# The queue engine stores a node group's rows first in its step, the row blocks are loaded two steps behind the store instead of three, and part of the preparation moves from VectorE to ScalarE

## What was changed

`LAG_WIN`, the lag at which the row blocks are loaded, goes from 9 to 8, and with it every lag behind it (`LAG_OUT` from 16 to 15). In SyncE's step the store of rows comes first, not last. In the preparation ScalarE makes many of the copies that VectorE made, 16 of the one-hot columns (in four portions, one ahead of the steps and one in each of steps 0 to 2), two scalings and the copies of the turned scalars; the split of the biases is done on one partition each for its three parts; some of VectorE's instructions change places; the histogram is one step later (`HIST` 3), and TensorE no longer waits for the whole preparation before step 0. The diff is cut to its core:

```diff
 LAG_Q, LAG_SCAN, LAG_MEAN, LAG_VAR, LAG_STD, LAG_TT, LAG_STORE = 1, 2, 3, 3, 4, 5, 6
-LAG_WIN = LAG_STORE + READY + 1
+LAG_WIN = LAG_STORE + READY
 LAG_X, LAG_OH, LAG_XS, LAG_Y, LAG_SUM, LAG_NORM, LAG_OUT = (LAG_WIN + 1, LAG_WIN + 1, LAG_WIN + 2, LAG_WIN + 3, LAG_WIN + 4,
                                                             LAG_WIN + 5, LAG_WIN + 7)
-HIST = 2
+HIST = 3
+ACT_DIGITS = (4, 4, 4, 4)
...
                 def step(i):
                     if i.value is None:
                         tables(i)
+                    t = i.back(LAG_STORE)
+                    if t.within(NG):
+                        after(sp, row_done, t)
+                        after(sp, packed, t)
+                        sp.dma_start(dram(rows_d, t.number * (G * ROW), [[ROW, P], [P * ROW, K], [1, ROW]]),
+                                     R[t.slot][:, :, :]).then_inc(c_stored[t.slot], 16)
                     t = i.back(LAG_WIN)
                     if t.within(NG):
...
-                    t = i.back(LAG_STORE)
-                    if t.within(NG):
-                        after(sp, row_done, t)
-                        after(sp, packed, t)
-                        sp.dma_start(dram(rows_d, t.number * (G * ROW), [[ROW, P], [P * ROW, K], [1, ROW]]),
-                                     R[t.slot][:, :, :]).then_inc(c_stored[t.slot], 16)
-
...
-                each(V.tensor_copy(W11[:, 0:F], WPRE[:, 0, :]))
-                each(V.tensor_copy(W11[:, F:P], WPRE[:, 0, :]))
-                each(V.tensor_copy(W33[:, 0:F], WPRE[:, 2, :]))
-                each(V.tensor_copy(W33[:, F:P], WPRE[:, 2, :]))
-                link(V.tensor_copy(bpost_b[:, :], bpost_c[:, :].broadcast_to([F, P])))
-                mark(weights_doubled)
+                dve.wait_ge(s_d, seen[0])
...
-                dve.wait_ge(weights_turned, 1)
-                each(V.tensor_copy(WPT[0], pT[0:F, 0, 0:3 * P].rearrange("p (a b) -> p a b", a=3)))
-                each(V.tensor_copy(WPT[1], pT[0:F, 1, 0:3 * P].rearrange("p (a b) -> p a b", a=3)))
-                each(V.tensor_copy(WP0T[:, :], pN[0:F, 0, 0:F]))
-                for h in range(2):
-                    each(V.tensor_copy(WET[:, h * F:h * F + F], pN[0:F, 0, F:2 * F]))
-                    link(V.tensor_copy(LM[:, h * F:h * F + F], pN[:, 0, 2 * F:3 * F]))
-                link(V.memset(LF[:, :], 0.0))
-                link(V.tensor_copy(LF[0:F, :], LM[0:F, :]))
-                mark(turned_copied)
...
+                dve.wait_ge(folded_copied, 1)
+                V.tensor_tensor(WN1[0:F, :], pN[0:F, 0, 0:F], ident_c[:, :], ALU.add).then_inc(folded_copied, 1)
                 dve.wait_ge(logs_done, 1)
                 link(V.tensor_tensor(tmp[:, :], log_deg[:, :], ends[:, :], ALU.mult))
                 link(V.reduce_sum(log_sum[0:NG, :], tmp[:, :], axis=AX.X))
                 mark(logs_summed)
-                dve.wait_ge(weights_folded, 1)
-                for u in range(3):
-                    each(V.tensor_copy(RF[:, u, :], pT[:, 0, 2 * u * F:(2 * u + 1) * F]))
-                    link(V.tensor_copy(RMp[:, u, :], pT[:, 0, (2 * u + 1) * F:(2 * u + 2) * F]))
-                each(V.tensor_copy(RM[0:F, :, :], RMp[0:F, :, :]))
-                each(V.tensor_scalar(RM[F:P, :, :], RMp[F:P, :, :], -1.0, None, ALU.mult))
-                each(V.tensor_tensor(WN1[0:F, :], pN[0:F, 0, 0:F], ident_c[:, :], ALU.add))
-                each(V.tensor_copy(QW[0:F, 0:F], WPRE[:, 1, :]))
-                each(V.tensor_scalar(QW[0:F, F:P], WPRE[:, 1, :], -1.0, None, ALU.mult))
-                each(V.tensor_copy(QW[F:P, 0:F], pN[F:P, 0, F:2 * F]))
-                each(V.tensor_scalar(QW[F:P, F:P], pN[F:P, 0, F:2 * F], -1.0, None, ALU.mult))
-                link(V.tensor_tensor(q_bias[:, :], pN[:, 0, 2 * F:2 * F + 1], bpre_c[:, :], ALU.add))
-                each(V.memset(LFq[F:P, :], 0.0))
-                each(V.tensor_copy(LMq[:, :], q_bias[:, :].broadcast_to([P, 3])))
-                link(V.tensor_copy(LFq[0:F, :], q_bias[0:F, :].broadcast_to([F, 3])))
-                mark(folded_copied)
+                link(V.reciprocal(tmp[:, :], log_deg[:, :]))
+                mark(scalars_inverse)
                 dve.wait_ge(avg_done, 1)
-                link(V.tensor_scalar(avg[:, 0:1], pX[:, 0:1], 1.0 / N, None, ALU.mult))
+                link(V.tensor_scalar(avg[:, 0:1], pY[:, 0:1], 1.0 / N, None, ALU.mult))
...
-                link(V.tensor_scalar(split_acc[:, :, :], split_hi[:, :, :], ident[0:3, 0:1], None, ALU.mult))
-                link(V.scalar_tensor_tensor(split_in[:, :, :], split_mid[:, :, :], ident[0:3, 1:2], split_acc[:, :, :], ALU.mult, ALU.add))
-                link(V.tensor_copy(split_lo[:, :, :], split_r2[:, :, :]))
-                link(V.scalar_tensor_tensor(bias3[:, :, :], split_lo[:, :, :], ident[0:3, 2:3], split_in[:, :, :], ALU.mult, ALU.add))
+                link(V.tensor_copy(bias3[64:65, :, :], split_r2[:, :, :]))
                 mark(biases_split)
...
-                        each(V.tensor_scalar(esc[:, 0, :], log_deg[:, :], avg[0:NG, 1:2], None, ALU.mult))
-                        link(V.tensor_scalar(esc[:, 1, :], tmp[:, :], avg[0:NG, 0:1], None, ALU.mult))
-                        mark(scalars_made)
-                    if n == 2:
-                        dve.wait_ge(scalars_turned, 1)
-                        for c in range(3):
-                            from_ = (pT[:, 0, :], pT[:, 1, :], pN[:, 0, :])[c]
-                            each(V.tensor_copy(esc_t[:, :, :, c + 1], from_[:, 0:K * NG].rearrange("p (k g) -> p g k", k=K)))
-                        dve.wait_ge(s_d, seen[0])
-                        mark(scalars_copied)
-                    if n == 1:
-                        for b in range(TB // 2, TB):
-                            each(V.tensor_scalar(oh_b[:, :, b, :], tb_b[:, :].rearrange("p (i c) -> p i c", c=TC), float(b), None, ALU.is_equal))
...
-                pe.wait_ge(logs_summed, 1)
-                mm(pX[:, 0:1], ones[0:NG, :], log_sum[0:NG, :], start=True, stop=True).then_inc(avg_done, 1)
-                pe.wait_ge(folded_copied, 1)
+                pe.wait_ge(folded_copied, 2)
...
-                pe.wait_ge(prep_done, 1)
+                pe.wait_ge(logs_summed, 1)
+                mm(pY[:, 0:1], ones[0:NG, :], log_sum[0:NG, :], start=True, stop=True).then_inc(avg_done, 1)
 
                 def windows(i):
 
                     if i.number == HIST:
 
                         pe.wait_ge(digits_made, 2)
+                        pe.wait_ge(digit_near, TB // 2)
...
+                act.wait_ge(s_w, 16 * 10)
+                pair = lambda ap: ap.unsqueeze(1).broadcast_to([F, 2, F])
+                A(W11[:, :].rearrange("p (h f) -> p h f", h=2), pair(WPRE[:, 0, :]), ACT.Copy)
+                A(W33.rearrange("p (h f) -> p h f", h=2), pair(WPRE[:, 2, :]), ACT.Copy)
+                A(bpost_b[:, :], bpost_c[:, :].broadcast_to([F, P]), ACT.Copy)
+                A(QW[0:F, 0:F], WPRE[:, 1, :], ACT.Copy)
+                A(QW[0:F, F:P], WPRE[:, 1, :], ACT.Copy, scale=-1.0).then_inc(weights_doubled, 1)
+                act.wait_ge(weights_turned, 1)
+                A(WPT[0], pT[0:F, 0, 0:3 * P].rearrange("p (a b) -> p a b", a=3), ACT.Copy)
+                A(WPT[1], pT[0:F, 1, 0:3 * P].rearrange("p (a b) -> p a b", a=3), ACT.Copy)
+                A(WP0T[:, :], pN[0:F, 0, 0:F], ACT.Copy)
+                A(WET[:, :].rearrange("p (h f) -> p h f", h=2), pair(pN[0:F, 0, F:2 * F]), ACT.Copy)
+                A(LM.rearrange("p (h f) -> p h f", h=2), pN[:, 0, 2 * F:3 * F].unsqueeze(1).broadcast_to([P, 2, F]), ACT.Copy)
+                act.wait_ge(weights_centred, 1)
+                A(LF[0:F, :].rearrange("p (h f) -> p h f", h=2), pair(pN[0:F, 0, 2 * F:3 * F]), ACT.Copy).then_inc(turned_copied, 1)
                 act.wait_ge(degrees_made, 1)
                 A(log_deg[:, :], deg[:, :], ACT.Ln, bias=1.0).then_inc(logs_done, 1)
-                act.wait_ge(prep_done, 1)
+                act.wait_ge(weights_folded, 1)
+                folded = pT[:, 0, 0:6 * F].rearrange("p (u t f) -> p u t f", t=2, f=F)
+                A(QW[F:P, 0:F], pN[F:P, 0, F:2 * F], ACT.Copy)
+                A(QW[F:P, F:P], pN[F:P, 0, F:2 * F], ACT.Copy, scale=-1.0)
+                A(LMq[:, :], pN[:, 0, 2 * F:2 * F + 1].broadcast_to([P, 3]), ACT.Identity, bias=bpre_c[:, :])
+                A(LFq[0:F, :], pN[0:F, 0, 2 * F:2 * F + 1].broadcast_to([F, 3]), ACT.Identity, bias=bpre_c[0:F, :])
+                A(RF[:, :, :], folded[:, :, 0, :], ACT.Copy)
+                A(RMp[:, :, :], folded[:, :, 1, :], ACT.Copy)
+                A(RM[0:F, :, :], folded[0:F, :, 1, :], ACT.Copy)
+                A(RM[F:P, :, :], folded[F:P, :, 1, :], ACT.Copy, scale=-1.0).then_inc(folded_copied, 1)
+
+                far = [0]
+
+                def digits(count):
+
+                    def distance(b):
+                        if b > 1:
+                            act.wait_ge(digit_near, b - 1)
```

(104 more changed lines are left out.)

## The program it belongs to

```python
e = edge_attr @ W_e + b_e
m = concat([x[dst], x[src], e]) @ W_pre + b_pre
# per destination node, over its edges:
mean, std, mx, mn = segment mean, std, max, min of m
avg_log = mean(log(deg + 1)); log_deg = log(max(deg, 1) + 1)
aggr = concat([mean, std, mx, mn])
out = concat([x, aggr, aggr * (log_deg / avg_log), aggr * (avg_log / log_deg)])
out = (out @ W_post + b_post) @ W_lin + b_lin
result = layernorm(x + out)
```

## Where the time went without the edit

| what | value |
|---|---|
| time, median of 3 | 848.75 us |
| the profiled execution: time, span | 847.66 us, 846.0 us |
| VectorE, TensorE, ScalarE, GpSimd busy | 93%, 87%, 83%, 56% of the span |
| VectorE busy from 27 to 60, 60 to 100, 100 to 140 us | 31.02, 35.43, 31.20 us |
| VectorE busy from 140 to 480 us, and 480 to 760 us | 332.29, 273.75 us |
| VectorE busy from 760 to 820, 820 to 846 us | 51.27, 9.90 us |
| start of ScalarE's first copy in step 0; VectorE's first scan | 42.90; 51.41 us |
| VectorE, 16 one-hot columns (3.49 us), three copies of turned scalars (1.52 and 0.86 us) | 43.23; 53.78 us |
| GpSimd, its 16 one-hot columns | 22.50 to 42.46 us |
| DMA engines busy in the steady stretch | 85 to 86% |
| store of rows, issue to landing (median) | 6.4 us |

### One profiled run, no edit

One profiled execution on the slowest core, in us unless ns is written; L12 is line 12 of the kernel. 1 busy time (PEld: TensorE's weight loads), 2 busy tenths in 40 slices (PEclk: granted clock), 3 DMA queues, 4 the chain that ended last, 5 costly groups with the idle time before them and its releaser, 6 DMA issues. The chain is left out here.

```text
span 846.0 us, 31757 instructions
## 1 busy us (share of the span) xinstructions
PE 740.0 (87%) x9961; PEld 554.5 (66%) x9962; DVE 788.3 (93%) x1346; ACT 700.9 (83%) x1669; POOL 477.4 (56%) x472
## 2 busy tenths in 40 slices
PE   1467869999999999999999999999999999999984
PEld 0345647776777767776777677677767777767763
DVE  8999969999999999999999999999999999999863
ACT  0037748999999999999999999999999999999765
POOL 7966675575567557556656655754754755640000
PEclk9878989999999999999999999999999999999998
DMA  2234588888898888878889878888898887987552
GB/s 62 73 115 120 129 196 169 191 192 174 191 208 182 199 194 181 196 178 194 191 170 201 193 174 192 184 195 184 179 198 184 191 189 173 205 185 137 95 115 53
DMA packets 290133, 142.27 MB, mean 168 GB/s; under 512 B 267808, under 2 KB 267936, under 8 KB 290084
## 3 DMA queue, kind: packets, MB, share of 16 engines
q1 hardware_dynamic: 222820, 103.15, 54.5%
q0 software_dynamic: 16464, 25.72, 14.3%
q10 hardware_dynamic: 50800, 12.80, 6.7%
HBM read 114.67 MB, written 26.89 MB: 167 GB/s over the span
## 5 line engine op out<-in xcount | busy, mean ns | idle before, releaser
L498 POOL DMA_INDIRECT XA<-in_x,idx x392 | 427.1, 1090 | 241.5 <-DMA idx<-in_src 128.4
L890 PE MATMUL pT<-RM,MM 128*64 128x192 f32 x1568 | 201.6, 335 | 5.1 <-DVE Z L791 4.9
L890 PE MATMUL pT<-RF,MU 128*64 128x192 f32 x1568 | 196.6, 328 | 0.0
L890 PEld LDWEIGHTS pT<-RM,MM 128*64 128x64 f32 x1568 | 106.0, 138 | 86.6 <-issue 75.9
L926 PE MATMUL pY<-WN,shared 128*64 128x64 f32 x3136 | 112.9, 225 | 42.6 <-ACT shared L1013 42.6
L926 PEld LDWEIGHTS pY<-WN,shared 128*64 128x64 f32 x3136 | 99.4, 138 | 56.4 <-ACT shared L1013 56.4
L934 PE MATMUL pQ<-XT,QW 128*128 128x512 f32 x196 | 113.3, 661 | 15.8 <-DVE MM L774 15.7
L774 DVE TENSOR_TENSOR_SCAN MM<-EM,MM,pQ 128x512 f32<-128x512 bf16 x98 | 124.8, 1274 | 1.2 <-ACT SQ L960 1.1
L890 PEld LDWEIGHTS pT<-RF,MU 128*64 128x64 f32 x1568 | 115.2, 138 | 14.2
L779 DVE TENSOR_TENSOR_SCAN SS<-EM,SS,SQ 128x512 f32<-128x512 bf16 x98 | 123.7, 1262 | 0.0
L1035 ACT ACTIVATE shared<-shared,rsd 128x64 f32<-128x64 f32 x392 | 104.3, 338 | 21.7 <-issue 16.9
(11 more groups left out here) (212 smaller groups left out, 997.9 us busy)
## 6 DMA issues: line engine op xcount, KB each, us to landing
EM<-mask_scratch SPq DMA_DIRECT2D x98, 512.0 KB
win_all<-row_scratch SPq DMA_DIRECT2D x784, 29.8 KB
row_scratch<-R SPq DMA_DIRECT2D x98, 136.0 KB, 6.4
XT<-in_edge_attr POOLq DMA_DIRECT2D x49, 256.0 KB, 3.9
shared_x<-in_x SPq DMA_DIRECT2D x48, 256.0 KB
out<-shared ACTq DMA_DIRECT2D x48, 256.0 KB
XA<-in_x,idx POOLq DMA_INDIRECT x392
idx<-in_src SPq DMA_DIRECT2D x25, 8.0 KB, 2.2
```

The source lines that it names most:

```text
L498: pool.indirect_dma_start(out=XA[t.slot][:, k, :], out_offset=None, in_=x[:, :], in_offset=bass.IndirectOffsetOnAxis(ap=idx[:, t.slot, k:k ...
L890: mm(T[at:at + HALF, k, 0:3 * F], of[t.slot][:, k * P + at:k * P + at + HALF], w[:, :, :].rearrange("p a b -> p (a b)"), start=(k % (K // ...
```

## Timing with the edit

The kernel needs nearly the same time, 0.36% less.

The kernel after took 846.62 us (median of 20 runs, 844.21 to 850.11), the kernel before, timed beside it, 850.12 us (20 runs, 848.24 to 854.94). The ratio is 0.9964 with a 95% interval of 0.9951 to 0.9976: 3.1 us, or 0.36%, less (the two medians by themselves lie 3.5 us apart). Timed once more in a later run, the ratio was 0.9949 (0.9926 to 0.9971). Two slow executions of that later run, of 1398.83 us after and 2485.53 us before against 844 to 856 us of all others, are in no ratio.

The account below looks back on a forecast made before the run. VectorE was taken to bound the steps (busy 606 of 620 us). Tail step 3.7, less 1.0 moved into full steps, plus 1 from the preparation made about 3.7 us saved: 845.0 us, range 838 to 850.

Parts of the forecast that it names:

- the change takes nothing from a full step: Steady steps, 140 to 760 us: VectorE, busy 606 of 620 us, bounds them and loses no work per full step.
- one step fewer is run at the tail, worth 3.7 us less 1: Tail: one step fewer saves 3.67 us, while about 1 us of its VectorE work moves into full steps.
- 16 us less of VectorE's preparation are given back at step 11, but for 0 to 2 us: Preparation: VectorE's 16 us less are mostly lost waiting for row blocks at step 11; 0 to 2 us remain.
- the blocks have about 5 us of slack in the steady stretch: Steady steps: row blocks issued from 402.3 to 406.3 us, wanted at 411.1, leave some 5 us for landing.

## Afterwards

### Why the prediction came out right, by steps that were partly wrong

The change lets SyncE store a group's rows first in its step, loads the row blocks (eight loads of stored rows for each group of nodes) two steps behind the store in place of three, and moves part of the preparation from VectorE to ScalarE. The forecast was 845.0 us, 3.75 us less than the 848.75 us measured then; the time was 846.62 us against 850.12 us side by side, 3.1 us less by the ratio of the two (3.5 us by the medians). The total came close by luck: the full steps, put at nothing, gave 2.3 us, and made up for a step fewer at the tail that did not pay and for a start that came later, not earlier.

**The main cause of the measured gain is a shorter full step, 7.622 to 7.628 us in place of 7.659 (two traces of each kernel), which saves 2.3 us over 79 steps; a part may come from the tail; the shorter preparation gives at most 0.3 us.** A scan is VectorE's instruction that opens its work on a group, and there are 98. Over two traces of each kernel, the 19th scan comes 1.6 us later after the change (means 183.3 for 181.7 us), the 79 steps from it to the last scan take 2.3 us less (602.8 for 605.1), the steps from there to the last rows 0.2 us less, and from the last rows to the end it is 1.2 us less (38.0 for 39.2). The sum is -2.2 us, the difference of the mean spans (847.5 and 845.3); the timings have 3.1.

*Forecast: the change takes nothing from a full step.* This was the step that failed first. The traces put what the step lost at one place, VectorE's multiplication of x and the reciprocal ahead of it (from the start of the reciprocal to the start of the instruction behind the multiplication 1.083 and 1.044 us, means of 240 to 720 us). In the code the multiplication waits for ScalarE's copy of the picked rows: before the change that copy ended 0.08 us ahead of the multiplication's start, after it 0.21 to 0.22 us ahead, so before it the copy came just in time or a little late. TensorE's granted clock was 1.00 in that stretch in both kernels.

Two parts of the change shorten the step. One is a detail of the diff: the bias that TensorE adds in each step was laid on a 65-row operand in place of three rows. With three rows TensorE's loads of that operand had 0.28 us of idle time in front of them in each step, with 65 rows 0.06 us. This part alone, on the kernel before, gave steps of 7.620 us, the whole of the difference. The other is the new lag and order, which alone gave 7.640 us, half of it, with the idle time still 0.28 us. Both together give no more than the first: all six traces with 65 rows have steps of 7.617 to 7.628 us. With the three-row bias put back alone, the kernel after had steps of 7.641 us and took 848.12 us in place of 846.18 on the same chip (means 848.4 and 846.2 us, with a standard error of 0.7 for the difference), so about half of the gain of 4 us measured there hangs on the bias form. I had read this operand as part of the preparation, where it is made, and not of the step, where it is used 98 times. By that form alone the time did not fall (ratios 1.0010, and 0.9991 in a second variant in which VectorE's one-hot columns also waited), because the head and the tail gave back the 2.5 to 3.3 us that the 79 steps saved; so it is shown as a shorter step, and as a shorter time only together with the new order. Why the load of three rows starts later, and why the new order shortens a step of three rows, isn't settled.

*Forecast: one step fewer is run at the tail, worth 3.7 us less 1.* Wrong. The tail's length is set by SyncE, not by VectorE's steps: when the last rows are stored, three groups of eight block loads are still to be issued, 17.1 to 17.2 us in both traces after the change and in one before, 19.0 us in the other before, and 20.0 to 20.8 us follow. That order (store a group, then load the one two before it) is the same in both kernels, only its place in the steps differs. VectorE's sum for group 84 (counted from 0) came 7.8 us earlier after the change (762.06 for 769.84 us), that for the last group 0.6 us earlier (836.51 for 837.15; 9.3 and 4.0 us in the second pair of traces, where the 19.0 us stand): it ran ahead and then waited 3.70 and 2.10 us for blocks. With lag and order changed alone the ratio was 0.9994 (0.9974 to 1.0015), without the 3 us. What the tail did gain is uncertain. It was 37.61 us before and 37.59 after in the first pair of traces, 40.80 and 38.40 in the second, and 1.8 of these 2.4 us are SyncE's slower issuing of the last blocks before the change, which nothing here explains. A smaller part goes with the order: with the store first, the last store followed its rows by 0.45 to 0.46 us in four traces and by 0.83 in one; with the store last, by 0.5 to 3.5 us (0.5 and 1.1 in the kernel before). Over the ten traces with steps of 7.6 to 7.7 us the tail is 37.9 us in the mean with the store first and 39.9 with the store last.

*Forecast: 16 us less of VectorE's preparation are given back at step 11, but for 0 to 2 us.* The wait was the right one, but its size was off: the first scan was 11.3 us earlier (forecast about 8), VectorE's busy time fell by 15.6 us, and the tenth scan came 1.8 to 2.5 us later than before, where the sum had counted 1 us of gain. SyncE stands at an index load until the gathers before it have landed, and the blocks and x stand behind it in its queue. The proof is the kernel in which this load no longer waits: the tenth scan moved from 115.5 to 106.9 us and the time to 838.52 us, 0.9886 (0.9864 to 0.9908) of the kernel before. The delay beyond the lead is mostly the new lag and order, in which x is loaded ahead of the blocks behind that index load: from the index load to the tenth scan it is 11.0 to 11.2 us in the four traces that have them with the old wait, 8.4 to 9.7 us in the five with the old order. With the new preparation and bias form but the old lag and order the tenth scan was at 112.6 us, against 113.0 and 112.9 before. The index load itself was 1.1 and 0.4 us later in the two traces after the change (104.38 and 103.69 for 103.3 us).

*Forecast: the blocks have about 5 us of slack in the steady stretch.* Right. Between 128 and 760 us VectorE waited once for row blocks, 0.32 us in one trace and 0.47 us in the other. It rests on the store standing first: with the lag shortened and the store left last the kernel took 1101.04 us, in steps of 10.3 us, since each block load then waited for the landing of the store just ahead of it.

*A thing that the forecast did not see* is how GpSimd's gathers fare beside VectorE's one-hot columns. In one trace a gather of 0.95 us took 6.46 us and ended 0.13 us behind VectorE's columns; in two more it was 7.25 and 4.97 us, to 0.12 and 0.86 us behind the end of the columns. In the two traces of the kernel before no gather was held, though its columns (43.23 to 51.29 us) ran beside four of them. The new preparation has VectorE's columns done at 39.56 us, before the gathers go on at 43.79. That this narrows the spread (highest of 20 timings 850.11 for 854.94 us) is an argument, not a result. The Trainium skill, page SBUF — State Buffer, section "SBUF: two separate sides", says that VectorE and GpSimd share a pair of ports as an exclusive lock, and that GpSimd can't write the descriptors of its transfers while VectorE runs an instruction of a two-port performance mode. The three held gathers (6.46, 7.25 and 4.97 us) fit such a lock, though they were held over a whole run of columns of about 0.18 us each; the gathers of the kernel before, 1.05 and 0.96 us inside the same columns, show that it doesn't always come to a hold. What decides between the two, no run here shows.

### What to carry to other kernels

When an engine's preparation is shortened, look for the first wait that all engines share behind it, and read what stands in front of that wait in the issuing queue: here 11 us of lead ended at one load that waited for gathers, and taking that wait out of the queue was worth more than the whole change. A pipeline with a step fewer ends earlier only if the engine whose steps are counted sets the tail; count what the issuing queue has left when the last store goes out. And ask of each rewritten operand where it is used, not only where it is made.

### What the runs showed of the hardware that I had not expected

- A bf16 operand of 65 rows (three used, the others zero) was loaded with less idle time before it than one of three rows: 2.5 to 2.6 us in 39 or 40 steps against 10.8 us in 39, in mean loads of 110 and 104 ns.
- When VectorE's one-hot columns and GpSimd's run at once, VectorE's are slowed far more: its 25 columns took 8.34 to 8.49 us in five traces, 4.35 to 4.66 us in the five where GpSimd's columns were done; GpSimd's 16 took 20.12 to 21.39 us in the former, 19.96 to 20.44 in the latter. The timeline of the kernel after:

```profile
22.13 21.39 POOL L524 TENSOR_SCALAR shared<-tb_b 128x392 bf16<-128x392 bf16 x16
...
31.21 8.35 DVE L654 TENSOR_SCALAR shared<-ta_b 128x392 bf16<-128x392 bf16 x25
```

- A single indirect gather can last until VectorE's stream of short instructions beside it ends: 6.46 us for 0.95. While it was held, VectorE's 25 columns took 4.35 us in place of 4.66.
